# Projection of the next attention chunk moved from ahead of a chunk's attention into its middle

## What was changed

`emit_projrope(j + 1)` is no longer emitted ahead of `emit_attention(j)`, but by a callback inside it, between query windows 1 and 2. The matmuls, the loads and the expert copies are the same, in the same order on the DMA queue.

```diff
-        def emit_attention(j):
+        def emit_attention(j, mid_cb=None):
...
             for qh in range(2):
                 for ws in range(2):
+                    if qh == 1 and ws == 0 and mid_cb is not None:
+                        mid_cb()
                     win0 = qh * 1024 + ws * 512
                     nkt = qh * 8 + ws * 4 + 4
...
         emit_projrope(0)
         for j in range(NCH):
-            if j + 1 < NCH:
-                emit_projrope(j + 1)
-            emit_attention(j)
+            cb = (lambda jj=j: emit_projrope(jj + 1)) if j + 1 < NCH else None
+            emit_attention(j, mid_cb=cb)
```

## What the kernel has to compute

```python
q = (x @ Wq + bq).reshape(b, s, h, hd)
k = (x @ Wk + bk).reshape(b, s, h, hd)
v = (x @ Wv + bv).reshape(b, s, h, hd)
q = _apply_rope(q, sin, cos)
k = _apply_rope(k, sin, cos)
scores = jnp.einsum('bqhd,bkhd->bhqk', q, k) * scale
scores = scores + jnp.where(causal, 0.0, -10000.0)
attn = jax.nn.softmax(scores, axis=-1)
ctx = jnp.einsum('bhqk,bkhd->bqhd', attn, v).reshape(b, s, h * hd)
return ctx @ Wo + bo
...
out = silu(xf @ Ws1 + bs1) @ Ws2 + bs2
for e in range(E):
    h = silu(xf @ We1[e] + be1[e]) @ We2[e] + be2[e]
    out = out + w[:, None] * h
```

## The kernel as it stood

| | before |
|---|---|
| time, median of 4 | 6152.3 us (6140.75 to 6522.44) |
| profiled execution, its own time | 6150.66 us |
| its span on the slowest core (core 5) | 6148.8 us (cores 6130.1 to 6148.8) |
| PE busy | 4933.3 us, 80% of the span |
| ACT busy | 1380.2 us, 22% |
| DVE busy | 910.0 us, 15% |
| POOL busy | 834.7 us, 14% |
| GpSimd's software DMA queue | 159.92 MB, 23.1% of 16 engines' span |

### Profiler output for the unedited kernel

One profiled execution on the slowest core, in us unless ns is written; L12 is line 12 of the kernel. 1 busy time (PEld: TensorE's weight loads), 2 busy tenths in 40 slices (PEclk: granted clock), 3 DMA queues, 4 the chain that ended last, 5 costly groups with the idle time before them and its releaser, 6 DMA issues. The chain is left out here.

```text
span 6148.8 us, 59961 instructions; the slowest of 8 cores (6130.1 to 6148.8 us)
## 1 busy us (share of the span) xinstructions
PE 4933.3 (80%) x22422; PEld 2136.3 (35%) x22422; DVE 910.0 (15%) x1133; ACT 1380.2 (22%) x1746; POOL 834.7 (14%) x717
## 2 busy tenths in 40 slices
PE   0061555555665999999999999999999999999996
PEld 0030111111122444444444444444444444444443
DVE  0010222222233011001001001001001101101104
ACT  0010333333443210220220220220121121121122
POOL 0001111111100000012112112102102202212201
PEclk9985777777777999999999999999999999999997
DMA  9949999999011110010010110100100100101001
GB/s 124 122 80 113 109 112 112 113 110 112 8 38 35 48 48 28 35 48 28 35 48 28 44 39 29 55 28 35 48 28 35 48 28 35 49 29 54 29 35 62
DMA packets 40553, 344.71 MB, mean 56 GB/s; under 512 B 5768, under 2 KB 6217, under 8 KB 16722
## 3 DMA queue, kind: packets, MB, share of 16 engines
q0 software_dynamic: 10368, 159.92, 23.1%
q1 hardware_dynamic: 29906, 180.98, 8.1%
HBM read 492.40 MB, written 159.38 MB: 106 GB/s over the span
## 5 line engine op out<-in xcount | busy, mean ns | idle before, releaser
L901 PE MATMUL pE<-x2bf,w1s 128*128 128x512 bf16 x9216 | 2009.8, 381 | 5.7 <-DMA w1s<-w1bf 5.7
L930 PE MATMUL pE<-h1bf,w2s 128*128 128x512 bf16 x9216 | 1992.0, 379 | 20.1 <-ACT h1bf L912 20.1
L912 ACT ACTIVATE h1bf<-pE,b_sb 128x512 bf16<-128x512 f32 x1152 | 792.0, 687 | 3154.1 <-PE pE L901 3154.1
L901 PEld LDWEIGHTS pE<-x2bf,w1s 128*128 128x128 bf16 x9216 | 905.3, 98 | 1107.7 <-issue 32.8
L930 PEld LDWEIGHTS pE<-h1bf,w2s 128*128 128x128 bf16 x9216 | 900.5, 98 | 1111.6 <-issue 28.4
L962 POOL TENSOR_TENSOR x<-x,tmp 128x512 f32<-128x512 f32 x512 | 647.9, 1265 | 3472.1 <-DVE tmp L953 3472.1
L521 ACT ACTIVATE et<-pS,cst 128x1024 bf16<-128x1024 f32 x320 | 385.3, 1204 | 287.6 <-PE pS L514 138.9
L953 DVE SCALAR_TENSOR_TENSOR tmp<-pE,b_sb,wb 128x512 f32<-128x512 f32 x256 | 192.2, 751 | 1586.5 <-PE pE L930 1583.4
L953 DVE SCALAR_TENSOR_TENSOR tmp<-pE,wb 128x512 f32<-128x512 f32 x256 | 177.1, 692 | 1618.8 <-PE pE L930 1618.8
L385 PE MATMUL pS<-xbf,wq 128*128 128x512 bf16 x256 | 70.7, 444 | 388.5 <-DMA wk<-wkr 388.0
L275 PE MATMUL pX<-identf_s,xstage 128*128 128x128 f32 x128 | 30.1, 416 | 358.6 <-DMA xstage<-x 353.3
(11 more groups left out here) (131 smaller groups left out, 1515.6 us busy)
## 6 DMA issues: line engine op xcount, KB each, us to landing
w1bf<-w1r POOLq DMA_DIRECT2D x18, 4096.0 KB, 162.7
w2bf<-w2r POOLq DMA_DIRECT2D x18, 4096.0 KB, 200.9
w1s<-w1bf SPq DMA_DIRECT2D x72, 1024.0 KB, 6.8
w2s<-w2bf SPq DMA_DIRECT2D x72, 1024.0 KB, 7.6
xstage<-x SPq DMA_DIRECT2D x16, 512.0 KB, 4.1
xres<-x SPq DMA_DIRECT2D x16, 512.0 KB, 3.7
y<-ybuf SPq DMA_DIRECT2D x16, 512.0 KB, 2.7
wv_sb<-wv POOLq DMA_DIRECT2D x8, 256.0 KB, 11.3
```

Of the source, the lines that this page charges most:

```text
L901: e.matmul(o, l, r, start=st, stop=sp),
L912: e.activation(out=o, in_=i, func=AF.Silu, bias=b), inc=tA)
L930: e.matmul(o, l, r, start=st, stop=sp),
```

## Expected

Weight loads queued behind expert copies, not TensorE, were taken to bound the attention stage. Moved windows 30.0 us plus hidden wait 3.7 make 34 us, so 6152 - 34 = 6118 us, with 6106 to 6134 holding it 8 times in 10.

## Measured

The kernel now needs 0.53% less time.

| | before | after |
|---|---|---|
| time, median | 6151.57 us | 6118.36 us |
| ratio to before | | 0.9947, 95% interval 0.9935 to 0.9959 |
| profiled span, slowest core | 6148.8 us (core 5) | 6116.5 us (core 1) |
| PE busy | 4933.3 us | 4934.5 us |

Some executions of both kernels took longer, up to 6784 us before and 6985 us after, with a lower granted clock on some cores; the ratio leaves them out.

A forecast was written before the change was run, and what follows sets the result against it.

The forecast's parts named there:

- The bottleneck: Attention stage: bound by weight loads queued behind expert copies, not by TensorE; 388.0 us idle in eight wk waits.
- The landing stays: Last period: wk for chunk 7 still lands at the same 1551 us, since bytes, issue order and issue point stay.
- The size of the moved work: Attention 6: first two windows, 30.0 us, leave the stretch behind the landing, plus a 3.7 us reciprocal wait; 34 us together.
- a reciprocal wait that would be hidden: Window 1 of attention 6: reciprocals run beneath projection 7, so the 3.68 us wait before the normalising matmul goes once.
- Gains in earlier periods don't count: Earlier periods: moved work and shorter waits only change which idle stretch TensorE has, as the copies set the pace.
- the long first wait: First wait for a wk load, 130.9 us: shrinks by 30 us as well, without another gain.
- A granted clock about 1% lower in the expert layers: Rival, after the attention stage: costs some 40 us, giving about 6160 us; slower by over 0.2% had chance 0.03.
- A landing that slips by the time won: Rival, last wk load: no change, at about 6150 us; a result within 0.2% had chance 0.08.

## Review

### Why the prediction was right

**The main cause.** The last wq/wk load stands behind the last of nine f32-to-bf16 expert copies on the GpSimd DMA queue, and TensorE can't project the last chunk before it lands. The change takes the first two query windows of the attention before it from behind that landing to ahead of it, into time in which TensorE stood idle. From the landing to the end of attention the kernel took 206.3 us before and 174.1 after, 32.3 less. With only the last projection moved the kernel had the whole gain (ratio 0.9946); with all but the last moved it had none (0.9998).

**How close the number is, and what of that is luck.** The prediction was 6118 us, and the median is 6118.36. The mechanism is confirmed, but the match within 1 us is partly luck: the interval of the ratio allows a gain of 25 to 40 us, and the last landing differs by 17 us between the cores of one execution. The profiled span of the slowest core fell by the same 32.3 us as the stretch behind the landing only because two differences of 3.1 us, both scatter between cores, cancelled.

**The bottleneck (right).** The prediction read the stage as bound by the loads, from 388.0 us of TensorE idle in eight waits for wk while the DMA engines moved 112 GB/s. The kernel before with the last wq/wk loads put ahead of the last copy took 0.9930 of its time, about 43 us less, where the idle ahead of the last projection had been 41.5 us; that projection then started without a wait for its weights. How one load fares in the queue is to be seen in the transfers into wk of the kernel before:

```profile
DMA to landing us min/median/max: 6.5/124.1/125.8
```

The 6.5 us is the first load, before which the DMA engines were idle (share 0.00 from 440 to 452 us); the other seven, each issued behind a copy, took 122.9 to 125.8 us. The Trainium skill (DMA: Bandwidth & Descriptors, Two DMAs through the same engine are not ordered) says that within one queue of one DMA engine descriptors start in order. By that rule a small load has to let a large earlier one start first, and the trace agrees, with its 124.1 us against 6.5.

**The landing stays (right, within the scatter).** The last wk load was expected at 1551 us, as before, and came at 1548.2 on the slowest core. Over all eight cores it came at 1534.2 to 1551.2 us before and at 1538.9 to 1548.2 after, with the median 4.3 us later.

**The size of the moved work (right to 1.4 us in sum, the hidden wait too large).** The prediction took 30.0 us for the two windows and 3.7 us for a reciprocal wait that would be hidden, 33.7 together; 32.3 was measured. It comes from four parts:

- The windows, measured from the first score matmul of window 0 to that of window 2 (1575.24 and 1604.89 us before), are 29.65 us.
- The reciprocal wait was hidden, though not beneath the projection, as the prediction had it, but in the idle time ahead of it: the reciprocals were done by 1509.4 us, and the projection began at 1548.2. But a small wait came with it. After a projection the second pair of score matmuls waits for the rotary multiply on VectorE to free a PSUM buffer. That wait had stood in window 0, 1.31 us, within the time counted as moved, and stands now in window 2, with 2.21 us. So from the first score of window 2 to its normalising matmul it is 5.26 us (1573.02 to 1578.28) instead of 7.26 (1604.89 to 1612.15): 2.0 less, and not 3.7.
- From the start of projection 7 to the first score behind it took 0.8 us longer on the core profiled. This is scatter: it is 23.5 to 25.3 us over the cores before and 23.4 to 25.4 after.
- The rest of the stage was 1.4 us shorter. It is 144.8 to 145.7 us over the cores before, and after 143.0 to 144.0 on six of them and about 145.8 on two. The cause was not traced.

Together: 29.65 + 2.0 - 0.8 + 1.4 = 32.3.

**Gains in earlier periods don't count (right).** The waits for reciprocals fell from 145.6 to 119.0 us, and a sum over all waits would have named that the source. With projections 1 to 6 moved alone it fell to 116.1 us and the time stayed at 0.9998 of before; with the last alone moved it stayed at 142.2 and the time fell to 0.9946. While the copies set the pace, what TensorE saves it spends waiting for the next load: with projections 1 to 6 moved alone the waits for weight loads grew from 388.0 to 420.5 us. The prediction also said that the long first wait would shrink by 30 us without another gain; it shrank by 35.2 (130.9 to 95.7). It is the time into which the change moves work: the idle ahead of the last projection is as long as before (45.8 against 41.5 us). With the last projection moved alone it is that idle which is filled, and it fell to 15.7 us.

**The rivals of the prediction (did not come).** A granted clock about 1% lower in the expert layers: from 2000 to 5000 us it was 0.99 to 1.00 in both kernels, the mean of the slowest core was 0.914 before and 0.921 after, and the stretch behind attention was 4391.2 and 4394.3 us. A landing that slips by the time won: its median over the cores slipped by 4.3 us, not by 33.

### What to carry to other kernels

Where a stage is paced by a transfer queue, look for the last landing and count only the work that must come after it. Here 33.7 us of work and waits were expected to leave the stretch behind it, and 32.3 did; saving time in the periods before paid nothing (ratio 0.9998). One window further (every projection between windows 2 and 3) gave 0.9910 instead of 0.9947, and moving a small urgent load ahead of a bulk copy on the same queue gave 0.9930 with two loads reordered. These two moves were not tried together. There must be idle time ahead of the landing to take the work: with the last projection moved alone, only 15.7 us of it were left. A total of waits over the whole stage ranks causes wrongly if the same engine waits for something else afterwards.

### What the runs showed of the hardware

**Cores with the same program drift apart in bulk copies.** The eight cores run the same program and issue the same transfers, yet the last load landed at 1534.2 us on the first and 1551.2 on the last in the kernel before, while projection 7 to the end of attention varied by only 3 us.

**This often decides the slowest core.** Before, cores 4 and 5 landed at 1550.6 and 1551.2 and had the longest spans, 6144.5 and 6148.8 us. After, core 1 landed last (1548.2) and was the slowest. It is not the whole of it: before, core 2 landed first and still had the third longest span, 6139.7 us, since its stretch behind attention was the longest, 4397.6 us.

**The late cores come in neighbouring pairs.** They were 4 and 5 before, 0 and 1 after (1547.1 and 1548.2 us), and 6 and 7 (1563.8 and 1564.8) in the kernel with all but the last projection moved. What makes the copies of one pair slower was not tried.
